# A state-space layer and its expert FFN on eight cores: the farthest tap of the second sequence's convolution moves from VectorE to ScalarE and GpSimd

### What does this kernel compute?

```python
# attention slot: a Mamba layer, x is (16, 512, 256), 512 channels, 16 states, K = 4 taps
xc, z = split(layernorm(x) @ W_in.T)
xc = silu(conv(xc, conv_w, padding=[(K - 1, 0)]) + conv_b)     # causal, each channel by itself
delta, Bm, Cm = split(xc @ W_x.T);  delta = softplus(delta @ W_dt.T + b_dt)
hs = scan(h = exp(delta * A) * h + delta * Bm * xc)             # along the 512 steps, 16 states a channel
y = einsum(hs, Cm) + Dp * xc
x = x + layernorm((y * silu(z)) @ W_out.T)
# then an FFN with 8 low-rank experts, top 2, on every token
x = x + layernorm(ffn(layernorm(x)))
```

### What does the change do?

For the second sequence ScalarE also writes the input of each block, scaled by its farthest tap, to a buffer `far`; GpSimd adds that, shifted by three steps, to the convolution; VectorE adds two taps, not three, and its second one counts for two in `conv_step`. The silu waits for all four additions. `far` lies in `work_b`. Beside it some positions move, one weight split of the FFN goes from GpSimd to VectorE, and the transposes at the start that keep TensorE warm go from 21 to 18.

```diff
-SUM_AT = ((7, 12, 16), (8, 11, 14, 15, -1))
+SUM_AT = ((7, 11, 16), (8, 11, 14, 15, -1))
...
-    XN_FLIP = (1, 2)
+    XN_FLIP = (1, 3)
...
-    DT_IN = (30, 31, 32, 35)
+    DT_IN = (30, 31, 32, 33)
...
-    BC_IN = 41
+    BC_IN = 43
...
-    XN_COPY = (7, 8)
-    X_COPY = (14, 15, 18, 24)
-    Z_COPY = (52, 54, 59, 65)
+    XN_COPY = (8, 9)
+    X_COPY = (14, 15, 21, 24)
+    Z_COPY = (51, 54, 57, 63)
...
-    BC_COPY = 42
-    SOFTPLUS = (35, 38, 41, 44)
+    BC_COPY = 40
+    SOFTPLUS = (35, 38, 41, 43)
...
-    SKIP = ((0, 2, 4, 5), (12, 13, 14, 15))
+    SKIP = ((0, 2, 6, 8), (12, 13, 14, 15))
...
-    CONV = ((13, 14, 15), (16, 17, 18), (19, 21, 23), (23, 25, 26))
+    CONV = ((13, 14), (16, 17), (19, 21), (23, 25))
+    FAR_ADD = (19, 21, 24, 28)
...
-    STATS2 = ((22, 25, 29, 32), (27, 28, 31, 35))
+    STATS2 = ((21, 25, 29, 32), (27, 28, 31, 35))
...
     # gpsimd, prep
+            if q in FAR_ADD:
+                c = FAR_ADD.index(q)
+                pool.wait_ge(far_tap, 0 + c + 1)
+                pool.wait_ge(conv_step, (TAPS - 1) * (DC * s + c + 1))
+                nc.gpsimd.tensor_tensor(xc[:, par, c, TAPS - 1:T], xc[:, par, c, TAPS - 1:T], far[:, c, 0:T - TAPS + 1], ALU.add)\
+                    .then_inc(far_tap_added, 1)
...
     # scalar, prep
                     nc.scalar.activation(xc[:, par, c], side[:, x_bank(c)], ACT.Identity, bias=conv_b[:, c:c + 1],
                                          scale=conv_w[:, c, TAPS - 1:TAPS]).then_inc(tap_ready, 1)
+                    act.wait_ge(u_tp, DC * s)
+                    nc.scalar.activation(far[:, c], side[:, x_bank(c)], ACT.Copy, scale=conv_w[:, c, 0:1]).then_inc(far_tap, 1)
...
                 act.wait_ge(conv_step, (TAPS - 1) * DC * (s + 1))
+                act.wait_ge(far_tap_added, 0 + DC)
                 nc.scalar.activation(xc[:, par], xc[:, par], ACT.Silu).then_inc(xc_ready, 1)
...
     # vector, prep
                 if q in CONV[c]:
-                    conv_tap(s, par, c, 1 + CONV[c].index(q), side[:, x_bank(c)])
+                    back = 1 + CONV[c].index(q)
+                    if back == 1:
+                        dve.wait_ge(far_tap, 0 + c + 1)
+                    conv_tap(s, par, c, back, side[:, x_bank(c)], steps=back)
...
-                                           ALU.mult, ALU.add).then_inc(conv_step, 1)
+                                           ALU.mult, ALU.add).then_inc(conv_step, steps)
...
-WARM_AT_START = 21
+WARM_AT_START = 18
...
-AFTER_POOL = [(-1, 'split', 0), (-1, 'split', 1), (3, 'split', 4), (6, 'split', 5), (7, 'split', 6)]
+AFTER_POOL = [(-1, 'split', 0), (-1, 'split', 1), (3, 'split', 4), (5, 'split', 5)]
...
# AFTER_DVE: (7, 'split', 6) is added, (9, 'prep', 8) becomes (8, 'prep', 8)
```

More of the change, by code:

```diff
@@ L162, in mamba_phase @@
     y1, sp_abs = work_a, work_a
-    g, sp_relu, u = work_b, work_b, work_b
+    g, sp_relu, u, far = work_b, work_b, work_b, work_b
     bx_ps = [ctx.enter_context(nc.psum_tensor(f"bx_ps{i}", [P, 512], F32)) for i in range(DC)]
@@ L181, in mamba_phase @@
     dve_passed = sem("dve_passed")
+    far_tap = sem("far_tap")
+    far_tap_added = sem("far_tap_added")
     pool_passed = sem("pool_passed")
@@ L714, in prep, with conv_tap @@
                 if q in CONV[c]:
-                    conv_tap(s, par, c, 1 + CONV[c].index(q), side[:, x_bank(c)])
-        def conv_tap(s, par, c, back, xin):
+                    back = 1 + CONV[c].index(q)
+                    if back == 1:
+                        dve.wait_ge(far_tap, 0 + c + 1)
+                    conv_tap(s, par, c, back, side[:, x_bank(c)], steps=back)
+        def conv_tap(s, par, c, back, xin, steps=1):
             if back == 1:
@@ L1171 @@
 AFTER_ACT = [(-1, 'split', 0), (-1, 'split', 1), (-1, 'prep', 13), (-1, 'tail', 22), (-1, 'base', 0), (-1, 'tail', 29), (-1, 'prep', 15), (-1, 'split', 2), (-1, 'split', 3), (1, 'tail', 39), (3, 'norm', 1), (4, 'split', 4), (5, 'prep', 0), (5, 'split', 5), (5, 'prep', 1), (7, 'prep', 5), (7, 'split', 6), (8, 'prep', 6), (9, 'split', 7), (9, 'prep', 8), (11, 'prep', 11), (13, 'prep', 13), (15, 'prep', 15)]
-AFTER_POOL = [(-1, 'split', 0), (-1, 'split', 1), (3, 'split', 4), (6, 'split', 5), (7, 'split', 6)]
-AFTER_DVE = [(-1, 'prep', 12), (-1, 'tail', 6), (-1, 'tail', 7), (-1, 'tail', 11), (-1, 'tail', 8), (-1, 'tail', 12), (-1, 'tail', 9), (-1, 'tail', 13), (-1, 'tail', 15), (-1, 'prep', 14), (-1, 'tail', 27), (-1, 'tail', 28), (-1, 'tail', 29), (-1, 'tail', 31), (-1, 'split', 2), (0, 'tail', 32), (1, 'tail', 35), (1, 'tail', 36), (1, 'tail', 41), (2, 'split', 3), (3, 'norm', 0), (3, 'norm', 2), (5, 'prep', 1), (5, 'prep', 2), (6, 'prep', 4), (8, 'prep', 6), (8, 'prep', 7), (8, 'split', 7), (9, 'prep', 8), (10, 'prep', 9), (10, 'prep', 10), (11, 'prep', 11), (12, 'prep', 12), (14, 'prep', 14)]
+AFTER_POOL = [(-1, 'split', 0), (-1, 'split', 1), (3, 'split', 4), (5, 'split', 5)]
+AFTER_DVE = [(-1, 'prep', 12), (-1, 'tail', 6), (-1, 'tail', 7), (-1, 'tail', 11), (-1, 'tail', 8), (-1, 'tail', 12), (-1, 'tail', 9), (-1, 'tail', 13), (-1, 'tail', 15), (-1, 'prep', 14), (-1, 'tail', 27), (-1, 'tail', 28), (-1, 'tail', 29), (-1, 'tail', 31), (-1, 'split', 2), (0, 'tail', 32), (1, 'tail', 35), (1, 'tail', 36), (1, 'tail', 41), (2, 'split', 3), (3, 'norm', 0), (3, 'norm', 2), (5, 'prep', 1), (5, 'prep', 2), (6, 'prep', 4), (7, 'split', 6), (8, 'prep', 6), (8, 'prep', 7), (8, 'split', 7), (8, 'prep', 8), (10, 'prep', 9), (10, 'prep', 10), (11, 'prep', 11), (12, 'prep', 12), (14, 'prep', 14)]
 def ffn_phase(nc, ctx, x2, w, out, consts, place, mamba, banks):
```

### Where does the old version spend its time?

The page is one execution under the profiler, slowest core; times in us unless marked ns, Lnnn a source line. Parts: engine busy times, 40 slices in busy tenths (PEclk is TensorE's granted clock), DMA queues, the critical chain, the costliest instruction groups (busy, mean ns, idle before and its releaser), DMA issues. The chain is left out here.

```text
span 431.4 us, 6180 instructions; the slowest of 8 cores (426.8 to 431.4 us)
## 1 busy us (share of the span) xinstructions
PE 365.6 (85%) x2039; PEld 290.1 (67%) x2039; DVE 325.9 (76%) x503; ACT 242.7 (56%) x382; POOL 240.2 (56%) x255
## 2 busy tenths in 40 slices
PE   5996678688988786967679579998999999999984
PEld 5435656465666576855667557777888788887873
DVE  2678999999999999999998975573186544353356
ACT  1568676788976647777367312765443235263332
POOL 0014695988995597996678350348443343525430
PEclk8998999889999999998699899999699999999998
DMA  6310032574714113155839894200000000000001
GB/s 176 102 52 2 0 65 59 124 150 110 146 36 99 43 27 75 24 112 109 141 81 196 196 257 127 49 2 0 2 0 2 1 1 2 0 26 24 0 2 49
DMA packets 11183, 28.76 MB, mean 67 GB/s; under 512 B 1712, under 2 KB 7088, under 8 KB 9104
## 3 DMA queue, kind: packets, MB, share of 16 engines
q0 software_dynamic: 2304, 16.78, 19.0%
q1 hardware_dynamic: 8848, 11.59, 10.2%
HBM read 10.48 MB, written 1.11 MB: 27 GB/s over the span
## 5 line engine op out<-in xcount | busy, mean ns | idle before, releaser
L785 DVE TENSOR_TENSOR_SCAN h<-da,bx_ps 128x512 f32<-128x512 f32 x128 | 150.2, 1202 | 1.4 <-ACT da L570 0.7
L427 POOL TENSOR_SCALAR v<-u_t,bc 128x512 f32<-128x512 f32 x126 | 87.7, 787 | 30.7 <-PE bx_ps L893 27.1
L570 ACT ACTIVATE da<-delta,a_neg 128x512 f32<-128x512 f32 x128 | 86.8, 717 | 14.9 <-DVE h L785 14.7
L1539 POOL TENSOR_TENSOR f_aw<-f_a,f_rw_all 128x512 f32<-128x512 f32 x31 | 40.8, 1321 | 88.7 <-DVE f_a L2001 46.9
L893 PE MATMUL ht_ps<-ident,h 128*128 128x128 f32 x368 | 61.2, 293 | 33.4 <-DVE h L785 15.6
L893 PE MATMUL bx_ps<-ident,v 128*128 128x128 f32 x512 | 79.8, 286 | 7.1 <-DVE h L785 4.9
L893 PEld LDWEIGHTS bx_ps<-ident,v 128*128 128x128 f32 x512 | 63.8, 149 | 24.3 <-issue 15.3
L893 PEld LDWEIGHTS ht_ps<-ident,h 128*128 128x128 f32 x368 | 44.1, 149 | 43.0 <-DVE h L785 35.6
L2001 DVE TENSOR_TENSOR f_a<-f_silu,bx_ps 128x512 f32<-128x512 f32 x32 | 21.9, 685 | 55.2 <-PE bx_ps L2067 34.5
L2067 PE MATMUL bx_ps<-f_x_t,f_w 128*128 128x512 f32 x192 | 50.7, 399 | 0.0
L401 POOL TENSOR_TENSOR hc<-h,cb 128x1024 f32<-128x1024 f32 x18 | 42.1, 2361 | 1.6 <-issue 1.6
(11 more groups left out here) (235 smaller groups left out, 598.1 us busy)
## 6 DMA issues: line engine op xcount, KB each, us to landing
y_ds<-hc POOLq DMA_DIRECT2D x9, 1024.0 KB, 8.9
part_sum<-part POOLq DMA_DIRECT2D x4, 1024.0 KB, 8.5
f_raw_w<-in_w_f SPq DMA_DIRECT2D x5, 576.0 KB, 12.2
cb<-c_rows SPq DMA_DIRECT2D x9, 256.0 KB, 3.8
part_sum<-work_b POOLq DMA_DIRECT2D x2, 1024.0 KB, 13.1
x<-in_x SPq DMA_DIRECT2D x2, 512.0 KB, 7.4
w_in<-in_w_in SPq DMA_DIRECT2D x2, 512.0 KB, 7.3
part_sum<-work_a POOLq DMA_DIRECT2D x1, 1024.0 KB, 9.6
```

Of the source, the lines that this page charges most:

```text
L427: nc.gpsimd.tensor_scalar(v[:, n % 2, j], u_t[:, par, j], bc[:, par, j, n:n + 1], 1.0, ALU.mult, ALU.mult).then_inc(v_ready, 1)
L570: nc.scalar.activation(da[:, n % 2, i], delta[:, par, i], ACT.Exp, scale=a_neg[:, i, n:n + 1])\
L785: nc.vector.tensor_tensor_scan(h[:, n % 2, i], da[:, n % 2, i], bx_ps[i][:, :], 0.0, ALU.mult, ALU.add).then_inc(scan_done, 1)
L1539: nc.gpsimd.tensor_tensor(aw[:, k], a[:, k], rw_all[par][k], ALU.mult).then_inc(aw_step, 1)
```

### How long did it take before?

| | |
|---|---|
| time, median of 3 (range) | 432.02 us (432.0 to 433.45) |
| profiled execution: its time, its span | 433.17 us, 431.4 us (core 5, the slowest) |
| spans of the eight cores | 426.8 to 431.4 us |
| busy: PE, DVE, ACT, POOL | 365.6, 325.9, 242.7, 240.2 us |
| the 128 scans on DVE | 150.2 us, 1202 ns each |
| second sequence's convolution: first and last start of a tap on DVE | 62.1 and 87.0 us |

### What happened to the run time?

The kernel now needs 1.1% more time.

| | before | after |
|---|---|---|
| time, median (range) | 432.13 us (432.0 to 433.45) | 438.25 us (437.93 to 438.54) |
| ratio after / before, 95% interval | | 1.0106 (1.0072 to 1.0140) |
| spans of the eight cores | 426.8 to 431.4 us | 432.6 to 436.8 us |
| busy: PE, DVE, ACT, POOL | 365.6, 325.9, 242.7, 240.2 us | 369.0, 323.2, 245.6, 243.3 us |

The account below looks back on a forecast made before the run. VectorE, busy throughout 62 to 88 us, was taken to set the pace. From 2.6 us gained, 1.4 us of waits left 1.2 us, less something for GpSimd; the forecast was 430.6 us, between 428.6 and 433.0.

Parts of the forecast that it names:

- 2.6 us of taps: Second sequence's convolution: four taps leave VectorE, each worth 0.66 us to the next start, so at most 2.6 us gained.
- 1.4 us lost to waiting for ScalarE's second copies: VectorE's first tap of a block waits for the second copy: 1.2 us at block three, a quarter microsecond at block one.
- "something" for GpSimd: Unsized deduction from the 1.2 us left: GpSimd is 91% busy from 88 to 110 us and starts that stretch later.
- both fit the free time in sum: ScalarE's four copies, about 0.65 us each, fit its 9 us free; GpSimd's 5.2 us of additions fit its 6.3 us.
- it had been placed: Third block's second copy on ScalarE, moved from position 18 to 21: end near 74.8 us, wanted by VectorE at 73.6.
- The strongest way to the other side: GpSimd lags 3 us at 88 us, its products and weighed states delay scans: about 433.5 us; slower by over 0.5%: 0.16.
- Taken as nothing: Three fewer warming transposes at the start and the weight split moved to VectorE late in the program: no effect.

### Why was the prediction wrong?

It forecast 430.6 us, with a range of 428.6 to 433.0, from three terms: 2.6 us of taps taken off a VectorE that is busy all the time, 1.4 us lost to waiting for ScalarE's second copies, and "something" for GpSimd. That sum alone gives 430.8 us at the earliest, so the forecast was below its own terms. The kernel takes 438.25 us, 6.1 us more than before by the medians (ratio 1.0106, interval 1.0072 to 1.0140).

**The main cause** is what the moved work made VectorE wait for: above all GpSimd's four additions, then ScalarE's copies. Between the starts of the first and the last scan (206.9 us, 200.9 before; medians of the eight cores) VectorE worked 1.8 us less (196.4 to 194.6 us) and waited 7.8 us more (4.5 to 12.3 us). With GpSimd's four additions and their waits left out, that stretch fell to 204.0 us, and VectorE's waits in the 30 us behind the convolution from 4.2 to 1.1 us. With the third block's copies alone put back to their earlier place it fell to 205.1 us, and with both to 202.5 us: 4.4 of the 6.0 us, with a whole time of 1.0025 times that of before (0.9979 to 1.0072). The additions are the larger of the two parts, 2.9 against 1.8 us. Some of this is the clock and not the edit: on the cores whose TensorE kept a granted clock of 1.00 from 10 to 20 us behind the first scan (two of the changed kernel's), the two parts are 1.9 and 1.4 us.

**The step that failed** is "both fit the free time in sum". Of GpSimd's 6.3 us of free time from 62 to 88 us, 4.7 were one wait ahead of a product and a weighing. The first two additions had to wait 1.5 and 2.2 us for VectorE's taps, and all four, 1.1 to 1.4 us each, stood ahead of products and weighings that VectorE and TensorE needed. State 8 was weighed 3.4 us later, counted from the first scan. Their size was not the fault: 5.2 us were forecast for the four, from a row of GpSimd that is a product and not an addition, and 4.7 us were measured.

**What made it worse** was a loop the prediction did not name: one buffer, weighed into on GpSimd for 4.7 us, added to `y_ds` by a transfer that lands 8 us later, and free only then. Before the change GpSimd already waited 0.5 us for that landing twice, each weighing beginning 0.13 us behind it, so a VectorE at 100% and this loop were neck and neck. This was shown by taking the additions away and putting the copies back: VectorE, now quicker, waited 3.2 us behind the convolution, and with two transfers cut to 1/64 of their bytes the wait was 1.0 us. Even then nothing was won: on the four cores that kept a clock of 1.00 from 10 to 20 us the stretch was 200.8 us, against 200.9 before, since VectorE worked 2.0 us less and waited 2.0 us more. A busy share of 100% told what VectorE did, not what it would win.

**The wait for ScalarE's copies** was right in kind and too small, 3.5 us in the median of the cores where 1.4 us was forecast: 1.2 us forecast for the third block, 2.25 us measured; 0.25 us for the first, 0.4 to 2.0 us measured on the eight cores. Counted from the first scan, the third block's second copy ended 1.3 us later than it had been placed. With the copies of that block put back three positions this wait fell to 0.20 us and the stretch by 1.8 us, to 205.1 us, and the waits behind grew by 0.8 us.

**The gain** was 1.8 us of VectorE's time where 2.6 us was forecast, four times the distance from a tap to the next start. On core 0 its instructions are 3.1 us shorter in sum, but they overlap each other by 1.2 us less. An instruction that starts behind a wait overlaps nothing ahead of it, and VectorE stood still 26 times, not 18 times.

**The strongest way to the other side** was named with the right mechanism, a GpSimd that lags and holds up products and weighed states. It was put at 3 us of lag, which is what came (3.4 us at state 8), but priced at 433.5 us and left within 16 chances in 100. The price left out that VectorE waits for the copies as well, and that TensorE, after it had waited for products, fell to half its clock: on core 0 its granted clock was 0.50 from 112 to 118 us, against 1.00 before. On the four cores where the clock stayed low longest VectorE waited another 1.2 us there, and on the other four it did not.

**Taken as nothing, or not mentioned:** the fewer warming transposes and the moved weight split, and most of the moved positions. With them alone, and the convolution as before, the stretch was 200.7 us against 200.9 us. By the whole time (ratio 1.0048, interval 1.0003 to 1.0093) a part outside the stretch is not excluded.

What stays open: the whole time of the run without GpSimd's additions did not fall with its stretch (ratio 1.0137, interval 1.0073 to 1.0202, from two executions). The part behind the last scan, 181 or 185 us by core, and the start, 43 to 47 us, cover differences of this size. It is also not shown why TensorE's clock fell early, from 10 to 20 us behind the first scan, on six cores of the changed kernel and on none before. The median stretch of these six is 1.6 us longer than that of the other two.

### What carries over to other kernels?

Before work is moved to an engine for its free time, see what that free time stands ahead of: a wait before an urgent instruction is no room, and in-order work put there delays everything behind it. Where the engine that is relieved is the busiest, look for the loop that is second by a hair (one buffer, one transfer, one landing): here waits of half a microsecond that repeat at the same place showed it. A copy that another engine will wait for should stand in its engine's order no later than its reader's place allows; with three positions more its reader waited 2.25 us here, and 0.20 us without them. And where medians over cores are compared, see first whether the cores had the same clock.

### What did the runs show of the hardware?

TensorE's granted clock differed between cores that run the same program. Two cores of the changed kernel in the FFN, from 300 to 340 us, core 0 and then core 5 (length; busy time of TensorE, its weight loads, VectorE, ScalarE and GpSimd; granted clock; DMA share; GB/s):

```profile
300.00:340.00 40.00, 38.59 (x193) 33.10 (x192) 22.21 (x48) 16.80 (x26) 19.62 (x14) 0.91 0.00 1
```

```profile
300.00:340.00 40.00, 38.59 (x211) 32.82 (x210) 24.20 (x50) 18.43 (x30) 21.19 (x15) 1.00 0.00 1
```

The first core needed 185.8 us behind the start of its last scan, the second 181.4 us, with the same program. The same split is there before the change (181.3 and 185.4 us): in both kernels every core at 0.91 or 0.92 in this window took 184.9 to 185.8 us, and every core at 1.00 took 181.3 to 182.4 us. In the scans, the fall to 0.50, which is the 1.2 GHz level, came on core 0 from 106 to 112 us, in which TensorE was busy for 3.20 of 6 us; from 112 to 118 us it stayed there. The Trainium skill, page "TensorE: Matmul & The Clock Gate", section "What's actually happening", says that the clock is set by "how busy the PE has been recently"; the windows from 106 to 118 us agree with it (5.42 us busy and a clock of 1.00 before the change, 3.20 us busy and then 0.50 with it).

An accumulating transfer of 1024 KB within the core's memory landed 7.9 us after its issue in the changed kernel; with two of them cut to 16 KB, these landed after 3.0 us. The Trainium skill, page "DMA: Bandwidth & Descriptors", section "SWDGE vs HWDGE vs iDMA", says that accumulating during a transfer can be had only from GpSimd's queue. In this kernel every such transfer is issued from there, so its issue also stands in GpSimd's order, some 0.9 us each.
